# A fused attention and expert block on one core: rows placed in two groups, and more sums by accumulating transposes

### Which function is being tuned?

```python
xn = _layernorm(x, axis=-1)
# _L0_attn_ref: over the 16 heads of each token, head size 8
att = jnp.einsum('bthd,btgd->bthg', q, k) / jnp.sqrt(jnp.float32(Dh))
att = jax.nn.softmax(att, axis=-1)
out = jnp.einsum('bthg,btgd->bthd', att, v)
s = out.reshape(B, T, D) @ Wout + bout
...
# _L0_ffn_ref: its own attention over S = 8 positions, then the experts
h1 = hidden_states + proj
ln2 = _layer_norm(h1, ln2_weight, ln2_bias)
logits = x @ router_weight
top_p, top_i = jax.lax.top_k(jax.nn.softmax(logits, axis=-1), 2)
top_p = top_p / jnp.sum(top_p, axis=-1, keepdims=True)
...
# a row's place among those of its expert, cap = 1280
within = jnp.arange(N * K) - offsets[sorted_exp]
dst = jnp.where(within < cap, sorted_exp * cap + within, T)
padded_tokens = jnp.zeros((T, H)).at[dst].set(x[order // K], mode='drop')
fc1 = jax.nn.gelu(jnp.einsum('ech,ehf->ecf', xt, moe_w1))
fc2 = jnp.einsum('ecf,efh->ech', fc1, moe_w2)
moe_out = jnp.zeros((N, H)).at[padded_tid].add(fc2.reshape(T, H) * padded_probs[:, None])
g = _silu(h1 + moe_out)
...
x = x + s * g
```

### Which lines change?

The rows of tiles 0 and 1 get their slots while the block still runs, counted up from the first of each expert's slots, and are copied there; those of tiles 2 and 3 get theirs amid the first batch of the attention, counted down from the last slot, and are copied when the first group has landed. The choices are made in three rounds instead of two. In the block the weights are normalized before the products with the values, and the sums over the products are made by transposes that add up, which also turn the block output; unit 4's value products go from VectorE to GpSimd. In the attention, the scores of batches 0 and 1 are summed by accumulating transposes, copied and turned back (before: the first half of batch 1 alone, by the identity). The diff, cut:

```diff
-PIECE_BANK, VALUE_BANK, SUM_BANK = 2, 3, 4
...
-POOL_UNITS = (5, 6)
...
+POOL_UNITS = (4, 5, 6)
...
+FIRST_TILES, SECOND_TILES = (0, 2), (2, TT)
+ROUTE_BANK = 2
...
-PE_SCORES, SCORE_BANK = 1, 0
...
+TURNED_SCORES = ((0, 0), (0, 1), (1, 0), (1, 1))
...
@@ -480,41 +500,30 @@
             def values_of_unit(u):
                 h, par = u // 2, u % 2
                 dve.wait_ge(W["s_exp"], u + 1)
-                wait_past(dve, "unit_kept", u - 1)
                 V.tensor_reduce(ssum[par], sc2[par], AX_X, ALU.add).then_inc(W["s_sum"], 1)
+                dve.wait_ge(W["s_sum"], u + 1)
+                V.reciprocal(srcp[par], ssum[par]).then_inc(W["s_rsum"], 1)
+                dve.wait_ge(W["s_rsum"], u + 1)
+                V.tensor_tensor(sc2[par], sc2[par], srcp[par].unsqueeze(3).broadcast_to([P, 2, S * QH, S]), ALU.mult).then_inc(W["s_norm"], 1)
                 if u in POOL_UNITS:
-                    dve.wait_ge(W["s_sum"], u + 1)
-                    V.reciprocal(ssum[par], ssum[par]).then_inc(W["s_rsum"], 1)
                     return
...
-                dve.wait_ge(W["v_placed"], h + 1)
+                dve.wait_ge(W["s_norm"], u + 1)
+                if h:
+                    dve.wait_ge(W["turned"], turn_of("b", h - 1, 1)[0])
+                dve.wait_ge(W["v_placed"], PLACED.index(h) + 1)
                 v = bank[VALUE_BANK][:, 0:S * G * HD].rearrange("p (s g d) -> p s g d", s=S, g=G)
                 for t in range(S):
-                    i = V.tensor_tensor(from_key(1, par, t).rearrange("p l (m d) -> p l m d", d=HD),
+                    i = V.tensor_tensor(value_to(par, t),
                                         sc2[par][:, :, t * QH:, t].unsqueeze(3).broadcast_to([P, 2, (S - t) * QH, HD]),
                                         v[:, t, 2 * par:2 * par + 2].unsqueeze(2).broadcast_to([P, 2, (S - t) * QH, HD]), ALU.mult)
                 i.then_inc(W["pv_prod"], 1)
-                dve.wait_ge(W["s_sum"], u + 1)
-                V.reciprocal(ssum[par], ssum[par]).then_inc(W["s_rsum"], 1)
-
-            def keep_unit(u):
-                h, par = u // 2, u % 2
-                dve.wait_ge(W["pv_ready"], u + 1)
-                dve.wait_ge(W["s_rsum"], u + 1)
-                if u >= 4 and par == 0:
-                    dve.wait_ge(W["turned"], turn_of("b", h - 2, 1)[0])
-                for l in range(2):
-                    at = (2 * par + l) * QH * HD
-                    i = V.tensor_tensor(block_out[:, h % 2, :, at:at + QH * HD].rearrange("p s (q d) -> p s q d", d=HD),
-                                        bank[SUM_BANK][:, l * S * QH * HD:(l + 1) * S * QH * HD].rearrange("p (s q d) -> p s q d", s=S, q=QH),
-                                        ssum[par][:, l].rearrange("p (s q) -> p s q", s=S).unsqueeze(3).broadcast_to([P, S, QH, HD]), ALU.mult)
-                i.then_inc(W["unit_kept"], 1)
 
...
+            def slots_of_rows(h, end, nth):
+
+                dve.wait_ge(W["pos_ready"], nth)
+                first = bank[ROUTE_BANK][:, NT * E:2 * NT * E].rearrange("p (n e) -> p n e", e=E)
+                rank = of_group(first if nth == 1 else bank[ROUTE_BANK][:, 0:NT * E].rearrange("p (n e) -> p n e", e=E), h, end)
+                base = bases[:, nth - 1].unsqueeze(1).broadcast_to([P, S, 2 * E])
+                if nth == 1:
+                    step(V.tensor_tensor(place, rank, base, ALU.add))
+                else:
+                    step(V.tensor_tensor(place, of_group(first, h, end), base, ALU.add))
+                    step(V.tensor_tensor(place, place, rank, ALU.subtract))
+                step(V.scalar_tensor_tensor(kept, rank, float(CAP), place, ALU.is_lt, ALU.mult))
+                step(V.tensor_tensor(placed, onehot.rearrange("p k (s a) e -> p k s (a e)", a=TT)[:, :, :, h * E:end * E],
+                                     kept.unsqueeze(1).broadcast_to([P, TOPK, S, 2 * E]), ALU.mult))
+                step(V.tensor_reduce(slot[:].rearrange("p k n -> p (k n)"), placed.rearrange("p k s (a e) -> p (k s a) e", e=E), AX_X, ALU.add))
+                if nth == 1:
+                    V.scalar_tensor_tensor(z2x[:, h:end, :, ROW - 1].rearrange("p a s -> p s a"), slot[:, 1].rearrange("p (s a) -> p s a", s=S), -2.0,
+                                           less.rearrange("p a s -> p s a"), ALU.mult, ALU.subtract)
+                at = slot[:].rearrange("p k n -> p (k n)")
+                step(V.scalar_tensor_tensor(behind, at, 0.0, unplaced[:, nth - 1], ALU.is_equal, ALU.mult))
+                V.scalar_tensor_tensor(scatter_at[:, nth - 1], at, -1.0, behind, ALU.add, ALU.add).then_inc(W["index_done"], 1)
+
...
             for u in range(2 * TT):
                 if u + 1 < 2 * TT:
                     scores_of_unit(u + 1)
-                if u >= 4 and u % 2 == 0:
-                    residual(u // 2 - 2)
+                if u >= 3 and u % 2:
+                    residual(u // 2 - 1)
+                if u == 5:
+                    first_norms()
+                if u == 6:
+                    first_choices()
+                if u == 7:
+                    spreads(2, 3, "mean2", "dev2", "spread2_done")
                 values_of_unit(u)
-                if u:
-                    keep_unit(u - 1)
-            dve.wait_ge(W["consts_in"], n_consts)
-            V.tensor_scalar(ebase1[:], C["ebase"][:], 1.0, None, ALU.add)
-            residual(TT - 2)
-            spreads(0, TT - 1, "mean2", "dev2", "spread2_done")
-            dve.wait_ge(W["spread2_done"], 1)
-            centred(0, TT - 1)
-            keep_unit(2 * TT - 1)
-            choices(0, TT - 1, 1)
-            dump = C["dump"][:].rearrange("p (k n) -> p k n", k=TOPK)
-            residual(TT - 1)
-            spreads(TT - 1, TT, "mean2", "dev2", "spread2_done")
-            dve.wait_ge(W["spread2_done"], 2)
-            centred(TT - 1, TT)
-            choices(TT - 1, TT, 2)
...
-            V.scalar_tensor_tensor(told[1], token_row(slot[:, 1], 0, TT), -2.0, less, ALU.mult, ALU.subtract)
-            step(V.tensor_scalar(other[:], slot[:], 0.0, None, ALU.is_equal))
-            step(V.scalar_tensor_tensor(placed[:, 0, 0:TOPK * NT // E].rearrange("p n e -> p (n e)").rearrange("p (k n) -> p k n", k=TOPK), dump, 1.0, other[:], ALU.add, ALU.mult))
-            behind = placed[:, 0, 0:TOPK * NT // E].rearrange("p n e -> p (n e)").rearrange("p (k n) -> p k n", k=TOPK)
-            V.scalar_tensor_tensor(scatter_at[:], slot[:], -1.0, behind, ALU.add, ALU.add).then_inc(W["index_done"], 1)
+                if u == 6:
+                    gates_of_rows(*FIRST_TILES, 1)
+                    slots_of_rows(*FIRST_TILES, 1)
 
...
             def pairs(s, p):
 
@@ -641,9 +678,11 @@
 
                     dve.wait_ge(W["q_copied"], list(POOL_SCORES).index(s) + 1)
                 wait_past(dve, "own", count["own"])
+
+                turned_before(s, p)
                 for i in range(2):
                     m = qk_product(V, score_pair(s, p)[:, i, :], s, 2 * p + i)
-                if (s, p) == (PE_SCORES, 0):
+                if (s, p) in TURNED_SCORES:
                     m.then_inc(W["q_read"], 1)
                     count["q_read"] += 1
                     return
...
@@ -729,10 +771,23 @@
 
             dve.wait_ge(W["zero_out"], 16 * 2 * CT)
             dve.wait_ge(W["zero_rows"], 16 * S)
+            dve.wait_ge(W["spread2_done"], 2)
+            centred(2, 3)
+            choices(2, 3, 2)
+            dve.wait_ge(W["turned"], len(TURNS))
             pairs(0, 0)
+            residual(TT - 1)
+            spreads(TT - 1, TT, "mean2", "dev2", "spread2_done")
             pairs(0, 1)
+            dve.wait_ge(W["spread2_done"], 3)
+            centred(TT - 1, TT)
+            choices(TT - 1, TT, 3)
+            lead(*SECOND_TILES)
+            differences(0)
+            gates_of_rows(*SECOND_TILES, 2)
+            slots_of_rows(*SECOND_TILES, 2)
             for s in range(S):
-                if s < S - 1:
+                if 0 < s < S - 1:
                     differences(s)
                 if s + 1 < S:
...
-            def value_sums(u):
-                par = u % 2
-                pe.wait_ge(W["piece_kept"], S)
-                units_made(pe, u + 1)
-                wait_past(pe, "unit_kept", u)
-                total = bank[SUM_BANK].rearrange("p (l m d) -> p l m d", l=2, d=HD)
-                for t in range(S):
-                    i = M.matmul(total[:, :, t * QH:, :], C["identf"][:], from_key(1, par, t).rearrange("p l (m d) -> p l m d", d=HD),
-                                 start=(t == 0), stop=(t == S - 1))
-                i.then_inc(W["pv_ready"], 1)
-
             def turn_block(h):
-                pe.wait_ge(W["unit_kept"], 2 * h + 2)
+
+                units_made(pe, 2 * h + 2)
                 for g in range(2):
-                    turn("b", h, g, block_out[:, h % 2])
+                    k, dst = turn_of("b", h, g)
+                    wait_past(pe, "turn_kept", k - 2)
```

(137 more changed lines are left out.)

261 lines of the change are left out of this document (135 added, 126 removed).

### Where does the old version spend its time?

How to read it: one execution, slowest core, us unless ns; L and a number is a source line. 1 busy time by engine, 2 the same in 40 slices (tenths; PEclk the granted TensorE clock), 3 DMA queues, 4 the chain that set the end, 5 groups by cost and what they waited for, 6 DMA issues and landing times.

```text
span 403.0 us, 5161 instructions
## 1 busy us (share of the span) xinstructions
PE 300.0 (74%) x1734; PEld 237.3 (59%) x1734; DVE 367.4 (91%) x499; ACT 175.8 (44%) x388; POOL 248.8 (62%) x268
## 2 busy tenths in 40 slices
PE   0846989495974473636267999999999999999890
PEld 0744567374663372236156679687779669668740
DVE  4999899979697999999999999999899999996666
ACT  2657383734172721110011667557672756561050
POOL 2397881892000577777773785587797777775271
PEclk9959899797896856959569899999999989999996
DMA  7599980000000111111113943213331321111936
GB/s 198 139 213 199 279 254 2 2 0 1 2 0 0 33 54 48 53 53 55 53 53 103 297 109 115 68 54 100 93 101 46 114 72 54 39 54 48 339 104 182
DMA packets 53719, 38.09 MB, mean 95 GB/s; under 512 B 5497, under 2 KB 50366, under 8 KB 53694
## 3 DMA queue, kind: packets, MB, share of 16 engines
q1 hardware_dynamic: 49086, 28.25, 28.0%
q0 software_dynamic: 4608, 9.51, 7.0%
HBM read 16.55 MB, written 21.20 MB: 94 GB/s over the span
## 4 chain that ended last, share of the span: by engine, by line
DVE 67%; PE 13%; issue 11%; ACT 5%; POOL 2%; DMA 2%; DVEq 0%; POOLq 0%; ACTq 0%
DVE prod L305 13%; DVE prod L297 12%; DVE score L651 12%; PE banks L831 4%; DVE stat L404 3%; DVE score L471 3%; POOL expert_rows L1420 2%; DVE score L638 2%; DVE hsum L675 2%; PE banks L992 2%; DVE hmax L669 2%; DVE prod L493 2%; PE banks L769 1%; DVE xn_all L526 1%; DVE flat L508 1%
## 5 line engine op out<-in xcount | busy, mean ns | idle before, releaser
L1392 POOL DMA_INDIRECT slot_rows<-rows_all,scatter_at x64 | 62.9, 982 | 60.5 <-DVE scatter_at L625 41.3
L1420 POOL DMA_INDIRECT expert_rows<-flat,to_at x80 | 79.8, 998 | 24.8 <-issue 20.9
L305 DVE TENSOR_TENSOR prod<-score,banks 128x2048 f32<-128x2048 f32 x32 | 70.9, 2268 | 3.5 <-PE banks L992 3.5
L992 PE MATMUL banks<-c_identf,prod 128*128 128x128 f32 x512 | 61.0, 282 | 13.2 <-DVE prod L305 13.2
L992 PEld LDWEIGHTS banks<-c_identf,prod 128*128 128x128 f32 x512 | 59.4, 147 | 14.3 <-DVE prod L305 14.3
L1355 POOL TENSOR_TENSOR prod<-rows_all,block_kv 128x64 f32<-128x64 f32 (+3 forms) x64 | 48.6, 794 | 16.1 <-ACT block_kv L1123 16.0
L297 DVE TENSOR_TENSOR prod<-banks,qkv_h 128x2048 f32<-128x2048 f32 x24 | 53.8, 2283 | 0.5
L651 DVE TENSOR_REDUCE score<-prod 128x512 f32<-128x4096 f32 x12 | 53.0, 4420 | 0.4
L962 PE MATMUL banks<-flat 128*128 128x512 f32 (+1 forms) x96 | 38.9, 550 | 4.4 <-ACT flat L1269 2.2
L856 PE MATMUL banks<-wx,qkv_h 128*128 128x128 f32 x192 | 31.8, 330 | 9.2 <-ACT qkv_h L1142 7.7
L831 PE MATMUL banks<-prod,c_identf 128*128 128x448 f32 (+7 forms) x128 | 37.8, 452 | 0.0
(11 more groups left out here) (196 smaller groups left out, 496.1 us busy)
## 6 DMA issues: line engine op xcount, KB each, us to landing
slot_rows<-prod SPq DMA_DIRECT2D x20, 264.0 KB, 7.9
flat<-slot_rows SPq DMA_DIRECT2D x16, 264.0 KB, 3.4
expert_rows<-prod SPq DMA_DIRECT2D x8, 512.0 KB, 6.0
flat<-expert_rows SPq DMA_DIRECT2D x8, 512.0 KB, 9.0
xn_all<-in_x SPq DMA_DIRECT2D x4, 512.0 KB, 4.8
flat<-in_w SPq DMA_DIRECT2D x16, 128.0 KB, 2.2
out<-rows_all SPq DMA_DIRECT2D x7, 256.0 KB, 3.2
expert_rows<-flat,to_at POOLq DMA_INDIRECT x80, 2.2
```

Of the source, the lines that this page charges most:

```text
L305: return eng.tensor_tensor(value_pair(a // 2)[:, a % 2, :].rearrange("p (g h d) -> p g h d", g=H, h=H), p.rearrange("p h g -> p g h").unsq ...
L992: i = M.matmul(head_bank(s, p)[:, a * P:(a + 1) * P], value_pair(p)[:, a % 2, g * D:(g + 1) * D], C["identf"][:], is_transpose=True, start ...
L1392: Q.indirect_dma_start(slots_d, bass.IndirectOffsetOnAxis(ap=scatter_at[:, k, n:n + 1], axis=0), z2x[:, h, s, part], None, element_offset= ...
L1420: Q.indirect_dma_start(expert_d, bass.IndirectOffsetOnAxis(ap=to_at[:, e % 3, a:a + 1], axis=0), ye[:, e % 2, a, :], None).then_inc(ye_out ...
```

### How fast was the old version?

| | before |
|---|---|
| median of 3 runs | 404.99 us (402.77 to 409.02) |
| span of the profiled execution | 403.0 us |
| busy: VectorE, TensorE | 367.4 us (91%), 300.0 us (74%) |
| busy: GpSimd, ScalarE | 248.8 us (62%), 175.8 us (44%) |
| chain that ended last | VectorE 67%, TensorE 13%, issue 11%, ScalarE 5% |

### What was predicted before the run?

VectorE bounds the kernel, its attention chain setting the end: 405 - 13.3 - 3.0 - 3.5 - 2 + 7 + 6 = 396 us, less some 3 us for a hidden projection wait, gives 393 us, range 384 to 404.

### Faster or slower?

Slower: a run takes 1.5% more time than it did.

| | before | after |
|---|---|---|
| median | 404.11 us (402.77 to 409.02, 4 runs) | 410.23 us (407.43 to 411.88, 4 runs) |
| ratio, 95% interval | | 1.0149 (1.0089 to 1.0209) |
| profiled execution: time, span | span 403.0 us | 411.88 us, span 410.1 us |
| VectorE busy, idle in the span | 367.4, 35.6 us | 355.8, 54.3 us |
| chain that ended last | VectorE 67%, TensorE 13% | VectorE 48%, TensorE 17%, GpSimd 12% |

The changed kernel is 1.5% slower, where 393 us was forecast. A second measurement beside other kernels gave 409.97 us and a ratio of 1.0148 (1.0076 to 1.0220).

What follows compares the result with a forecast made beforehand.

Steps and rivals of the forecast that it cites:

- The work term: On VectorE: 13.3 us of score sums and 3.0 us of value products shed, about 7 us of routing gained.
- score sums: Attention: the sums of three half batches go from VectorE to TensorE, 3 x 4.42 = 13.3 us less.
- routing work: On VectorE: a third round of choices and a second round of slot arithmetic, together about 7 us more.
- normalizing the weights: In the block: normalizing before the product costs what scaling the sums did.
- A third round of choices: Routing on VectorE: about 20 operations of 0.22 us more, part of the about 7 us gained.
- the turned scores: Attention: 32 transposes a half hold the second half of batch 0's values, about 3 us of new wait.
- all turned tiles: Block: value products wait for 36 transposes, up to 9 us against some 5 us of other work; about 3 us in all.
- waits that would vanish: On VectorE: 3.5 us for TensorE's value sums, some 3 us for the last tile's projection, about 2 us at the tail.
- The unit given to GpSimd: Block: one more unit's value products go from VectorE to GpSimd, 3.0 us less for VectorE.
- The wait for the last tile's projection: The last tile's wait for its projection, hidden behind the first products, takes off some 3 us.
- The copies: Copies of rows to slots, started in the block, end some 30 us sooner; only about 2 us counted, at the tail.
- The strongest way to the other side: Seven TensorE round trips at its lower clock, 3 to 4 us uncovered each: 25 us, 414 us; slower had chance 0.10.

### Why was the prediction wrong?

**The main cause.** The change took 11.6 us of work off VectorE, the engine that sets the end, and gave it 18.7 us more of waiting: busy 367.4 to 355.8 us, idle 35.6 to 54.3 us. Two of the new waits alone, 7.1 us for TensorE's turning of the batch 1 scores and 5.0 us for its turning of tile 0 of the block, made the difference between a gain and a loss: with TensorE's and ScalarE's programs reordered so that they shrank to 1.0 and 2.6 us, and nothing else changed, the kernel took 401.5 us (ratio 0.990, interval 0.985 to 0.995, to the kernel before) where the change as made took 410.2 us (1.015). VectorE's idle time fell from 54.3 to 44.8 us by it.

**The work term held.** The forecast counted 13.3 us of score sums and 3.0 us of value products off VectorE, and 7 us of routing work onto it: 9.3 us net, against 11.6 us measured (14.0 us in a second profile of the changed kernel; a VectorE instruction is up to 4.4 us longer beside GpSimd's, and how many are differs from one execution to the next). The sums went from twelve to nine (13.2 us). With batch 0's scores put back on VectorE in the reordered kernel, the time rose by 11 us for 8.8 us of work. That normalizing the weights costs what scaling the sums did is right too: 5.5 us of products in place of 5.8 us. A third round of choices put alone into the kernel before cost 2.3 us, where the forecast had 4.4 us.

**The step that failed is the size of the waits.** The forecast had 3 us for the turned scores and 3 us for all turned tiles, and took off 3.5, 3 and 2 us for waits that would vanish: 2.5 us less of waiting in all. Measured were 18.7 us more: five new waits came to 24.9 us where the forecast had 6, and 8.6 us of old waits went, all ahead of 133 us. In detail:

- The turned scores. The forecast set 32 transposes against the work that VectorE has meanwhile, as if TensorE began when the products were ready. The transposes were quick, 5.1 and 3.7 us for the two halves, but the first began 7.5 us after its products (168.7 against 161.2 us), behind five key projections that each waited for ScalarE, and the second behind the first. Begun at 161.2 us, both would have been through by about 170 us (an estimate from these durations), and VectorE had other work until 171.7 us. Moving the transposes amid the projections cut the wait from 7.1 to 2.4 us and the time to a ratio of 0.9993.
- The turned tiles. The forecast set 36 transposes, up to 9 us, against 5 us of work; that leaves 4 us for one tile, and it counted 3 us for all. They took 4.85 to 7.07 us, and only two of the four tiles kept VectorE waiting. For tile 0 they took 4.85 us and would have fitted; they began 6.3 us after the products (54.15 against 47.8 us), behind rows that ScalarE had not centred. With ScalarE's program reordered the wait went away and the ratio fell to 1.0015. The other tile is the last, below.
- The unit given to GpSimd. The forecast took 3.0 us off VectorE and asked nothing of the new owner. GpSimd does this unit behind the key products of all eight units, until 90.4 us, and VectorE may not overwrite the weights until then: it waited 4.85 us. With unit 4 alone put back on VectorE the time was 411.6 us, and with it put back in the reordered kernel 401.5 us, the same as without: the move was worth nothing, either way. A further 2.18 us of waiting for GpSimd, for unit 5, is there with unit 4 on either engine and not in the kernel before. GpSimd now begins such a unit only behind VectorE's normalized weights; the forecast asked for the price of normalizing first, and not who waits for it. No run undid that order alone.
- The wait for the last tile's projection that was to be hidden (3 us taken off). The kernel before shows no such wait on VectorE, so there was nothing to take off. In the changed kernel the projection is there in time, but the first products wait 3.1 us for TensorE's first queries, which stand behind the 36 transposes of the last tile (6.65 us, at a mean granted clock of 0.61).

**The copies.** The forecast let them end 30 us sooner and counted 2 us for it. The rows were loaded 15 us sooner (202.4 instead of 217.6 us), and it brought nothing: the first expert started at 222.1 instead of 220.5 us, because in TensorE's program it stands behind the value sums of batch 1, for which VectorE sets the time. With half of the copies left out of the kernel before, the rows came 43 us sooner, the first expert 4.4 us sooner, and the profiled span was 403.4 against 403.0 us. That the copies are off the path was foreseen; that TensorE's order holds the experts, and the copies only for 2.64 us in the kernel before, was not. The 2 us counted for the tail did not come: behind 180 us VectorE is idle for 18.3 us before and 18.5 us after.

**The strongest way to the other side** was named as round trips through TensorE with 3 to 4 us uncovered in each, at its lower clock, for 414 us. The direction was right, and the kind of wait, for which the forecast gave a chance of 0.10. But it was not seven like waits: of the waits for turned data two were long, of 7.1 and 5.0 us, and the late start made them so and not the clock. The transposes behind the 7.1 us wait took 5.1 and 3.7 us, at granted clocks of 0.71 and 1.00, where this way had 8 us and more for each. The clock had a part in the shorter waits: with the turnings amid the projections, the first half took 6.42 us at 0.56 and VectorE waited 2.4 us; with ScalarE's centring moved ahead as well it took 5.05 us at 0.72 and VectorE waited 1.0 us.

**What stays open.** The reordering of the two programs gained 8.7 us in the medians, and the two waits shrank by 8.5 us, so they fit; but with the second half of batch 1 put back on VectorE (its wait gone, 4.4 us of work back) the time was 410.4 us, and the 2.7 us that should have shown are in the profiled executions (2.3 us) but not in the medians. From here on VectorE is no longer alone on the path: with both reorderings and GpSimd's products held back, VectorE ended its last row sum 5.1 us sooner and the time stayed at 400.4 us, since it then waited 3.2 and 5.4 us for the experts' rows and what follows from them. The split of the remaining 401 us between the two chains was not measured further. Even reordered, the kernel is 8.5 us above the forecast of 393 us: the waits for GpSimd (7.0 and 3.1 us) and for the first queries (2.3 us) are still there, and no run shows what each of them costs. No run undid the grouping of the rows by itself.

### What carries over to other kernels?

When work moves from the engine that sets the end to another, price two things: the work, and the time at which the new owner gets to it. The second is read in the new owner's program: list what stands ahead of the moved instruction, and what those instructions wait for. Here the work came out within 2.3 us of the forecast, and two start times were off by 6.3 and 7.5 us. A change that loses by such waits may be one reordering from a gain, so look at the trace of after before taking it back.

Before a transfer is hurried, look whether its consumer stands behind something else in its engine's order.

### What did the runs show of the hardware?

**A VectorE instruction can be held for as long as a GpSimd instruction runs.** VectorE's 128x1024 difference of two operands in SBUF takes 1.22 us. Beside GpSimd's products it took 5.60 us, to 1.1 us past their end (297.08 to 302.68 us; the products to 301.59 us), and with the products held back 1.22 us again. In the same stretch the products of VectorE with one operand in PSUM kept their 2.24 us each. The Trainium skill, SBUF — State Buffer, section "Who interferes with whom", states the rule: a VectorE instruction with two SBUF inputs and a GpSimd instruction that reads SBUF exclude each other, and the second to start waits for the first to finish, while one with a single SBUF input is not touched. By that rule, the trace agrees. In the runs of the reordered kernels one or two such collisions of about 4 us come and go with shifts of a few microseconds.

**Transposes in a row overlap, and here the clock rose over a stretch that held nothing else.** Windows of after around the last turned tile of the block (36 transposes from 125.55 us on) and around the second turned half of batch 1 (columns as in the tables by stage):

```profile
125.55:128.50 2.95, 2.95 (x14) 2.95 (x15) 2.61 (x13) 0.49 (x1) 2.34 (x3) 0.50 0.17 51
131.00:132.00 1.00, 1.00 (x12) 1.00 (x10) 0.00 (x0) 0.00 (x0) 0.69 (x2) 1.00 0.20 67
175.10:178.70 3.60, 3.55 (x33) 3.32 (x31) 0.00 (x0) 0.01 (x1) 2.69 (x4) 1.00 0.16 53
```

That is one 128x128 transpose of float32 each 0.21 us at a granted clock of 0.50 (1.2 GHz), and each 0.11 us at 1.00 (2.4 GHz). A single one lasts 0.27 us in the trace (272 ns at the least, 273 in the median of the 128 that turn scores). The Trainium skill, TensorE: Matmul & The Clock Gate, section "Part 4: PE-mode transpose", has about 275 ns for one in bf16 within a kernel. The duration of a single one agrees with that; the pace in a row is less than half of it at the full clock, and it is the pace that sets the price of a turned tile.

The same section of the Trainium skill says that transposes don't engage the full clock. Here the measurement differs, and it decides: TensorE had been idle for 10.07 us when the 36 transposes began, it ran nothing else up to 132.04 us, and by then the granted clock had gone from 0.50 to 1.00.
